# Row turns ahead of the bank wait, four gathers moved into the last tile, one more folded unit, six more identity turns at the end

**Profile.** One profiled execution on the slowest core, in us unless ns is written; L12 is line 12 of the kernel. 1 busy time (PEld: TensorE's weight loads), 2 busy tenths in 40 slices (PEclk: granted clock), 3 DMA queues, 4 the chain that ended last, 5 costly groups with the idle time before them and its releaser, 6 DMA issues.

```text
span 243.2 us, 5128 instructions
## 1 busy us (share of the span) xinstructions
PE 211.2 (87%) x1036; PEld 105.8 (44%) x1036; DVE 207.5 (85%) x250; ACT 208.7 (86%) x1858; POOL 177.3 (73%) x206
## 2 busy tenths in 40 slices
PE   7568779979888898998987999989974999999786
PEld 7424233323343353544433454545342454554465
DVE  0128699999999999999999999989987979789941
ACT  2019399999999999699999999899999998899951
POOL 5777777777777777777798789899896576598600
PEclk9988799999999999999999999999998899999979
DMA  2356779961222111111110110100100000000000
GB/s 42 90 141 193 265 257 336 342 152 42 45 48 47 30 27 30 23 26 28 19 23 12 26 26 17 23 16 21 21 16 8 0 3 3 0 1 3 1 0 0
DMA packets 10272, 14.62 MB, mean 60 GB/s; under 512 B 4209, under 2 KB 5601, under 8 KB 10242
## 3 DMA queue, kind: packets, MB, share of 16 engines
q1 hardware_dynamic: 6146, 10.10, 13.5%
q0 software_dynamic: 4096, 4.20, 8.5%
HBM read 14.28 MB, written 0.00 MB: 59 GB/s over the span
## 4 chain that ended last, share of the span: by engine, by line
PE 31%; DVE 23%; ACT 19%; issue 13%; POOL 10%; DMA 2%; DVEq 0%
PE t_ps L501 18%; ACT product L633 15%; DVE product L592 15%; DVE pij L579 8%; POOL emb L384 7%; POOL product L397 3%; PE job_ps L449 3%; PE job_ps L453 2%; DMA emb<-tbl,ids_sb 2%; ACT product L636 2%; PE t_ps L546 1%; PE job_ps L459 1%; PE job_ps L442 1%; ACT emb_t L622 1%; PE job_ps L423 1%
## 5 line engine op out<-in xcount | busy, mean ns | idle before, releaser
L633 ACT ACTIVATE product<-product 128x64 f32<-128x64 f32 x828 | 179.7, 452 | 4.5 <-DVE product L592 4.3
L592 DVE TENSOR_TENSOR product<-t_ps,emb 128x1024 f32<-128x1024 f32 (+4 forms) x156 | 153.9, 1021 | 24.1 <-PE t_ps L501 13.0
L633 ACT ACTIVATION_READ_ACCUMULATOR product<-product 128x1 f32 x828 | 172.8, 366 | 0.0
L501 PE MATMUL t_ps<-k_sb,emb_t 64*128 64x512 f32 (+5 forms) x624 | 146.2, 564 | 17.6 <-DVE product L592 12.0
L384 POOL DMA_INDIRECT emb<-tbl,ids_sb x128 | 121.6, 950 | 36.5 <-issue 34.7
L501 PEld LDWEIGHTS t_ps<-k_sb,emb_t 64*128 64x128 f32 x624 | 52.9, 190 | 62.8 <-issue 42.8
L579 DVE TENSOR_REDUCE pij<-product 128x16 f32<-128x1024 f32 (+5 forms) x86 | 63.9, 751 | 2.9 <-POOL product L397 2.8
L397 POOL TENSOR_TENSOR product<-product 128x256 f32<-128x256 f32 (+5 forms) x72 | 55.0, 768 | 14.7 <-DVE product L592 11.6
L622 ACT COPY emb_t<-job_ps 128x128 f32<-128x128 f32 (+1 forms) x28 | 16.1, 576 | 18.9 <-PE job_ps L423 18.8
L636 ACT ACTIVATE product<-product 128x64 f32<-128x64 f32 x60 | 27.4, 457 | 0.1
L636 ACT ACTIVATION_READ_ACCUMULATOR product<-product 128x1 f32 x60 | 22.1, 369 | 0.0
(11 more groups left out here) (48 smaller groups left out, 57.8 us busy)
## 6 DMA issues: line engine op xcount, KB each, us to landing
emb<-tbl,ids_sb POOLq DMA_INDIRECT x128, 2.5
k_sb<-k_cols SPq DMA_DIRECT2D x2, 496.0 KB, 7.3
k_sb<-k_cols SPq DMA_DIRECT2D x2, 464.0 KB, 6.7
k_sb<-k_cols SPq DMA_DIRECT2D x2, 432.0 KB, 5.0
k_sb<-k_cols SPq DMA_DIRECT2D x2, 400.0 KB
k_sb<-k_cols SPq DMA_DIRECT2D x2, 368.0 KB, 3.5
k_sb<-k_cols SPq DMA_DIRECT2D x2, 336.0 KB, 4.5
k_sb<-k_cols SPq DMA_DIRECT2D x1, 608.0 KB, 4.5
```

The source lines that it names most:

```text
L501: done = pe.matmul(t_ps[g % T_BUFFERS][:, half, 0:width], rows[own, m, :], k_sb[own, at:at + width], start=True, stop=True)
L592: done = dve.tensor_tensor(product[g % PRODUCT_BUFFERS][:, 0:2 * width].rearrange("p (h x) -> p h x", h=2), t_ps[g % T_BUFFERS][:, :, 0:wi ...
L633: done = act.activation(terms, terms, ACT.Copy, accum_out=act_ps[:, at:at + 1])
```

**Starting point.**

| what | before |
|---|---|
| time, median of 3 runs (lowest to highest) | 245.8 us (243.59 to 248.6) |
| the profiled execution: its own time / its span | 245.05 us / 243.2 us |
| TensorE busy | 211.2 us (87%) |
| VectorE busy | 207.5 us (85%) |
| ScalarE busy | 208.7 us (86%) |
| GpSimd busy | 177.3 us (73%) |
| chain that ended last: TensorE, VectorE, ScalarE, issue, GpSimd | 31%, 23%, 19%, 13%, 10% |
| one gather, line 384, GpSimd (128 of them) | 0.95 us |
| one fold step, line 397, GpSimd (72 of them) | 0.77 us |
| one summing instruction, line 579, VectorE (86 of them) | 0.75 us |

**Reference program.**

```python
e = jnp.stack([tbl_f[ids[:, f]] for f in range(32)], axis=1)       # (512, 32, 64)
rows, cols = np.triu_indices(32, k=1)
p, q = e[:, rows, :], e[:, cols, :]
pij = jnp.einsum('bpe,dpe,bpd->bp', p, kernel, q)                  # (512, 496)
z = pij @ W.T + b                                                  # (512, 256)
h = jnp.concatenate([z, dense_ctx], axis=1)                        # (512, 272)
h = jnp.maximum(h @ W_top1 + b_top1, 0.0)                          # (512, 512)
h = jnp.maximum(h @ W_top2 + b_top2, 0.0)                          # (512, 256)
y = h @ W_top3                                                     # (512, 1)
```

**Modification.**

- SUMMED_BY: unit 17 of tile 2 goes from D to P, so tile 2 has nine folded units and not eight.
- EARLY_GATHERS and GATHERS_WITH: 18 gathers are issued among tile 2's folds (22 before), and the last four at the start of tile 3, three ahead of its first fold and one within it.
- LAST_TAIL_PARTS: in the last tile, parts of tile 2's tail are moved, most of the later ones by one to two units towards the end.
- In the first tile the wait for a bank stands behind the row turns; where identity turns into the bank follow a row turn it stands right ahead of them.
- At the end four identity turns are put ahead of the wait for ScalarE's copy of the turned sums, behind the wait for the bank, and `fill(job_ps, 2)` becomes `fill(job_ps, 4)`.

```diff
--- before.py
+++ after.py
@@ -62,7 +62,7 @@
 
 SUMMED_BY = ("DADADADDADADAADAADADADADADADADADADADADA",
              "DADADADDADADADDADDADADADADADADAPAPDPADA",
-             "DADADADDAPADADPADDADAPADAPADAPADAPDPAPA",
+             "DADADADDAPADADPADPADAPADAPADAPADAPDPAPA",
              "DADADADPAPAPADPADPADAPAPAPAPAPAPAPDPADD")
 assert all(len(by) == UNITS for by in SUMMED_BY)
 POOL_UNITS = tuple(tuple(u for u in range(UNITS) if by[u] == "P") for by in SUMMED_BY)
@@ -72,8 +72,8 @@
 POOL_LAG = 6
 
 
-EARLY_GATHERS = (32, 28, 10, 0)
-GATHERS_WITH = ((), (3, 1, 0), (3, 6, 3, 3, 3, 3, 1, 0), (0,) * 13)
+EARLY_GATHERS = (32, 28, 10, 3)
+GATHERS_WITH = ((), (3, 1, 0), (3, 5, 1, 2, 3, 2, 2, 0, 0), (1,) + (0,) * 12)
 assert all(len(a) == len(b) for a, b in zip(GATHERS_WITH, POOL_UNITS))
 assert sum(EARLY_GATHERS) + sum(sum(each) for each in GATHERS_WITH) == (TILES - 1) * FIELDS
 assert all(not UNITS_OF[u][3] for units in POOL_UNITS for u in units)
@@ -169,8 +169,9 @@
 TAIL_PARTS = {9: (0, 0, 4), 12: (1, 0, 3), 13: (1, 3, 6), 14: (1, 6, 8),
               19: (2, 0, 2), 20: (2, 2, 4), 21: (2, 4, 6), 22: (2, 6, 8), 23: (2, 8, 10), 24: (2, 10, 12),
               30: (3, 0, 2), 31: (3, 2, 4), 32: (3, 4, 6), 33: (3, 6, 8), 37: (4, 0, 2)}
-LAST_TAIL_PARTS = {**{u: part for u, part in TAIL_PARTS.items() if part[0] < 3},
-                   27: (3, 0, 2), 28: (3, 2, 4), 29: (3, 4, 6), 30: (3, 6, 8), 33: (4, 0, 2)}
+LAST_TAIL_PARTS = {9: (0, 0, 4), 12: (1, 0, 4), 13: (1, 4, 8), 18: (2, 0, 2), 19: (2, 2, 4), 20: (2, 4, 6),
+                   22: (2, 6, 8), 23: (2, 8, 10), 24: (2, 10, 12),
+                   28: (3, 0, 2), 30: (3, 2, 4), 31: (3, 4, 6), 32: (3, 6, 8), 35: (4, 0, 2)}
 TAIL_STEPS = (BLOCKS, D1 // 128 * BLOCKS, H1 // 128 * 3, H2 // 128 * 4, H2 // 128)
 FIRST_JOB_LAG, JOB_LAG = 2, 3
 
@@ -473,8 +474,6 @@
             for g in range(TOTAL):
                 tile, u = divmod(g, UNITS)
                 m, i0, n, extra = UNITS_OF[u]
-                if g >= T_BUFFERS and tile == 0:
-                    pe.wait_ge(product_ready, g + 1 - T_BUFFERS)
                 bank = t_ps[g % T_BUFFERS][:, 0, :]
                 for kind, *job in jobs_at(g):
                     if kind == "rows":
@@ -482,15 +481,17 @@
                             fill(bank, FILL_GROUPS.get(job[1], 0))
                         transpose_rows(*job)
                         if g in FILL_COPIES:
+                            if g >= T_BUFFERS:
+                                pe.wait_ge(product_ready, g + 1 - T_BUFFERS)
                             fill(bank, 2)
                     else:
                         tail(*job)
 
+                if g >= T_BUFFERS:
+                    pe.wait_ge(product_ready, g + 1 - T_BUFFERS)
                 if g in FILL_UNITS:
                     fill(bank, 1)
                 pe.wait_ge(job_done, rows_job(tile, m))
-                if g >= T_BUFFERS and tile > 0:
-                    pe.wait_ge(product_ready, g + 1 - T_BUFFERS)
                 rows = emb_t[tile % 2]
                 at, width = first_column(2 * m) + i0 * DIM, (n + extra) * DIM
                 if tile == 0:
@@ -520,8 +521,9 @@
                 done = transpose_pij(TILES - 1, c)
             done.then_inc(last_mm, 1)
 
+            pe.wait_ge(product_ready, TOTAL - T_BUFFERS + 1)
+            fill(t_ps[free_first][:, 0, :], 4)
             pe.wait_ge(last_act, 1)
-            pe.wait_ge(product_ready, TOTAL - T_BUFFERS + 1)
             for c in range(EARLY_BLOCKS):
                 add_z(c)
 
@@ -529,7 +531,7 @@
             for o in range(H1 // 128):
                 pe.matmul(h1_ps[o], w1c_sb[:, o * 128:(o + 1) * 128], ctx_sb[:, TILES * ROWS:(TILES + 1) * ROWS],
                           start=True, stop=False)
-            fill(job_ps, 2)
+            fill(job_ps, 4)
 
             pe.wait_ge(dve_summed, through(DVE_ORDER, TOTAL - 1))
             pe.wait_ge(act_copied, 2 * TILES)
```

**Estimate beforehand.** It took waits to pace three places: TensorE for a bank, VectorE for GpSimd, and TensorE idle with a lowered clock at the end. Gains of 0.6, 1.3 and 1.2 us gave 245.8 - 3.1 = 242.7 us, range 239.5 to 246.0 us.

**Outcome.** New time over old: 1.0287, so slower.

| what | before | after |
|---|---|---|
| time, median of 4 runs each | 247.2 us (243.59 to 248.95) | 251.71 us (250.99 to 252.33) |
| ratio to before, 95% interval | | 1.0287 (1.0229 to 1.0345): slower |
| profiled execution: its own time / span | 245.05 / 243.2 us | 250.99 / 249.2 us |

The ratio leaves out executions that are over 1.5% above the fastest of their kernel, here two of the four before, so it is not the ratio of the medians. Nineteen later executions of the kernel before have the median 245.47 us.

The account below looks back on a forecast made before the run.

Parts of the forecast that it names:

- First tile: At the start, turning rows ahead of TensorE's 1.97 us wait for a bank was to win 0.6 us.
- Between tiles 2 and 3: Between tiles 2 and 3, VectorE's 2.3 us wait for GpSimd nearly goes and the clock holds: 1.3 us.
- End: At the end, identity turns in TensorE's idle time hold the clock for the last 16 matmuls: 1.2 us.
- The named way to the other side: Last tile: four gathers (3.8 us) put GpSimd behind, VectorE waits, clock drops, 248 us; slower by over 2%: 0.07.
- Together 3.1 us: Whole kernel: the gains at the start, between tiles 2 and 3 and at the end sum to 3.1 us.

**Why the prediction was wrong.**

The prediction said 242.7 us, 3.1 us faster, within 239.5 to 246.0 us. Measured was 251.71 us against 247.2 us, a ratio of 1.0287.

**The main cause.** In the middle of the last tile TensorE waits 2.35 us for a copy that ScalarE makes too late, and then runs at half clock for about 10 us. It comes from the new places of that tile's tail parts, for which the prediction had no term. The later parts move towards the end, but stage 1 of tile 2's tail now ends one unit sooner, and the first three parts of stage 2 stand one unit sooner too. Put alone into the kernel before, the new places make it 4.0% slower (1.031 to 1.0484): VectorE loses 7.0 us there from unit 17 to unit 23 of the last tile. The kernel after loses 6.9 us in the same stretch, and from unit 23 to unit 37 only 0.3 us more, so the later parts cost little. The loss has these steps:

- ScalarE's copy of the last tile's turned rows comes late: it starts 3.18 us after the turn, before the change 0.95 us. In the kernel before with the new places alone, the order on ScalarE's queue does this. Stage 1 ends at unit 13 and not 14, so the step on its result moves ahead of unit 10's sums. ScalarE, which works in order, stands there until TensorE has caught up (2.05 us with the new places alone, 2.13 us with this cut of stage 1 alone), and then has one more unit of sums between that step and the copy: 5.64 us and not 3.08 us. The Trainium skill, "TensorE: Matmul & The Clock Gate", section "Architectural detail", says that ScalarE's queue is strictly first in, first out. The traces agree: in the kernel after, the rows are turned by 199.88 us, and the copy starts at 202.40 us, behind sums that ScalarE works through without a pause.
- In the kernel after, a second thing makes the same copy late. ScalarE waits only 0.30 us at that step, and its queue is 2.08 us behind the kernel before already at the copy of the turned sums (192.70 us against 190.62), while VectorE is level. With stage 1 cut as before, the copy of the turned rows would start at about 202.2 us (an estimate: 192.70 us and the 9.49 us that ScalarE needs from the one copy to the other in the kernel before), against 202.40 us measured. So in the whole change either thing is enough, and which share each has was not tried: no run has the kernel after with the old cut.
- Stage 2's first part moves from two units behind the turn to one, so TensorE has four matmuls fewer ahead of its need of that copy. The wait is 2.35 us. In the kernel before it is 1.56 us with the stage 1 cut alone and 0.32 us with stage 2 moved alone. In the kernel after with the first three parts of stage 2 one unit later it is 1.66 us, and the profiled execution loses 1.6 us and not 6.9 us.
- Behind the 2.35 us of idle TensorE its granted clock is 0.50 for about 10 us, in a stretch where TensorE is what the others wait for. With ten identity turns in the hole the clock stayed at 1.00, and the loss was 2.3 us instead of 6.9 us; the whole kernel came to 1.0005 of before. So 4.6 us of the 6.9 us are clock, 2.3 us are the wait. The same page of the Trainium skill, Part 1, has the clock in two states, 2.4 GHz when the array is busy and 1.2 GHz when idle. The rows have the same two levels, 1.00 ahead of the gap and 0.50 behind it, though at 0.50 TensorE is busy 4.00 of 4 us in 208 to 212 us.

**First tile, 0.6 us expected.** The prediction let the row turns run inside TensorE's 1.97 us wait for a bank, and counted the 0.55 us from a turn to its products as won. Of these, the turn took 0.14 us (26.05 to 26.19 us); then came two identity turns into the bank, which after the change still stand behind the wait for it. So at that place some 0.14 us could be won, by an estimate from these rows, and in the profile after TensorE waited there for gathered rows (0.48 us) and not for the bank. In the profiled pair VectorE's product of unit 16 stands 0.57 us earlier. But three other kernels with the new order stood between 0.78 us earlier and 0.81 us later than that profile of before, and three with the old order between 2.05 us earlier and 0.61 us later. That the size agrees in one pair of traces is luck as far as these runs show; the gain is not shown.

**Between tiles 2 and 3, 1.3 us expected.** Four gathers leave GpSimd's queue in tile 2 and one more folded unit enters it. VectorE's 2.3 us wait for GpSimd near 184 us went, and the clock in 186 to 189 us rose from 0.63 to 1.00, as forecast. But the folded unit was priced only as GpSimd time. GpSimd's queue was already full there (nine gathers between 142 and 160 us), the new fold ended late, and VectorE waited 2.0 us for it at 160 us. From unit 18 of tile 2 to unit 17 of tile 3 the kernel after lost 0.7 us. Without the ninth folded unit, and with the gathers still moved, the same way was 2.4 us shorter than before; in two more kernels with the fold (the three tail parts one unit later, the ten turns in the hole) it was 0.8 us shorter. Those two had a like wait (2.2 and 2.1 us), but only in the kernel after did the clock fall behind it:

```profile
164.00:168.00 4.00, 4.00 (x16) 1.80 (x12) 3.74 (x5) 3.42 (x35) 3.66 (x6) 0.61 0.09 16
```

So the fold gives two thirds or more of VectorE's 2.4 us back. That ScalarE, busy 24.80 of 25 us, would take most of such a gain was well seen: without the ninth fold ScalarE gained 0.4 us where VectorE gained 2.4 us. What the prediction did not follow is where that comes due, at the late copy above.

**End, 1.2 us expected.** Six identity turns more were to hold the clock for the last 16 matmuls. From VectorE's product of unit 37 to the end it is 14.8 us before and 13.5 us after, 1.3 us less. The 16 matmuls take 2.02 us and not 3.34 us, at a clock of 1.00. Two more kernels with the new end also have 13.5 us, and the new tail places alone leave 14.8 us. So this step was right, but not in each execution: without the ninth fold, and with the same new end, the profile has 16.2 us and the clock at half from 237.7 to 244.5 us.

**The named way to the other side.** The prediction gave it 248 us, by the gathers in the last tile: GpSimd would fall behind. The time did end on that side, and the clock did drop, but not in that way. The last tile's rows were turned at 199.22 us against 199.16 us before, and in the last tile GpSimd, far from behind, waited for VectorE; 150 to 236 us, kernel after:

```profile
POOL product L398 <- DVE product L594: 16.1, 8, 9.8
```

The failed step is the sum itself, "Together 3.1 us": the part of the diff that moved the tail parts of the last tile by one or two units was put at nothing, and what it makes of ScalarE's queue and of TensorE's need of the copy was never followed. Alone it costs 7.0 us of VectorE's time and makes the kernel 4.0% slower.

**What to carry to other kernels.**

Where work is placed by a table, follow each moved entry onto every in-order queue that it feeds: a stage that ends one slot sooner on one engine can put its consumer ahead of work that it then delays. Where one engine gains and another, busy throughout, does not, look for the next place at which the first needs the second. On an engine that sets the pace, price a wait by the idle time plus what the clock loses after it; here a loss of 2.3 us became 6.9 us. To find where a small total comes from, line two traces up by one instruction per unit, and read where the difference steps.

**What the runs showed of the hardware.**

A gap of 2.35 us on a busy TensorE was followed by the half clock in all three profiles that had it, for 6.8 to 10 us. Gaps of 1.56 and 1.66 us at the same place were not followed by it in the profiled executions. Both kernels also had executions of 249 us and more, whose traces were not kept, so what slowed those stays open. The length of a gap does not settle it: ahead of 161.47 us one of 1.41 us was followed by a lower clock in the kernel after, and gaps of 1.55 and 1.52 us at that place in two other kernels were not. With ten identity turns, 1.31 us of work, in the same hole a gap of 1.11 us was left, and the clock stayed at 1.00.
